# A pre-norm decoder layer on 8 cores: fp16 halves taken before the transposes by ACT and GpSimd, and DVE's preparation work moved away

## The chip, the cores and the metric

The kernel runs on the 8 cores of one Trainium2 chip. The metric is the device time of one execution in microseconds, taken on the slowest core. The batch of 64 is shared out, 8 samples to a core, and each core holds all weights; the cores don't talk to each other. In what follows PE is TensorE, DVE is VectorE, ACT is ScalarE, POOL is GpSimd and SP is the queue that issues the DMAs.

## The reference

Each sample is a row of 128 tokens with 256 features. All weights are float32, and so is the result.

```python
x = x + self_attn(layernorm(x))        # 16 heads of 16, causal, T5 bias of 32 buckets, biases on qkv and proj
x = x + cross_attn(layernorm(x), ctx)  # 16 heads of 16, mask over the 128 context rows
x = x + ffn(layernorm(x))              # FF = 704, silu(gate) * up

def fp4_quant_dequant(x):              # blocks of 16 along the last dim
    scale = max(abs(xb)) / 6, at least 1e-12
    q = _GRID[searchsorted(_MID, abs(xb / scale))] * sign(xb) * scale
# _GRID = 0, 0.5, 1, 1.5, 2, 3, 4, 6; applied to x, to h and to w_gate, w_up, w_down
```

## The kernel before

**The split in halves.** To keep float32's accuracy with fp16 products, every operand is held as two fp16 numbers, a leading half (the value rounded to fp16) and a trailing half (what is left), and each product is three matmuls: leading with leading, leading with trailing, trailing with leading (`PRODUCTS`). Activations need the feature on the partitions, so each row block is transposed on PE first. Before the change such a block goes as float32: two PE transposes of 128x128 (`transpose_rows`, L1750) into one of two PSUM banks called `work0` and `work1`; ACT takes the leading half out of the bank (`take`, L674); DVE takes the trailing half as bank minus leading half (`rest`, L1163) and frees the bank. Six such transposes are made for each sample: `L_xnT` (the first layer norm), `A_ctxT` (the context), `A_attT` (self-attention's rows), `B_yT` (the second layer norm), `C_attT` (cross-attention's rows) and `C_xqT` (the quantised third layer norm). The transposes of the feed-forward's hidden row, `E_hT0` and `E_hT1`, go the same way.

**Stages.** A sample passes through six stages in six steps of a software pipeline: L (first norm, q, k, v, row maxima), A (self-attention and projection), B (cross-attention's scores), C (its values and projection, third norm, quantisation), D (gate and up products, silu), E (down product, result). Step t works on sample t in stage L, t-1 in A and so on; there are 13 steps. Within them four units of four heads each pass through score products on PE, two exponentials on ACT (`probs_hi` in fp16 L710, `probs` in float32 L713), the trailing half of the probabilities on POOL (`probs_lo`, L424), and values on PE (L1839).

**Order and waits.** Every engine's program is a list of calls written out by hand for the whole run (such as `L_xnT(1)`, `max_L0(0)`), and `USES` lists which of the two `work` banks each product takes and in which order. An engine executes its list in order, and waits on counting semaphores.

**Rounding to fp4.** `to_units` (DVE, L1093 to L1101) divides each block of 16 by its scale. `round_constant` (DVE) makes a constant whose addition rounds to the grid: an AND that keeps the exponent bits (L1108), then a maximum and a product (L1111). Adding the constant, subtracting it and multiplying by the scale are three passes over the data, mostly on POOL (`round_units`, `round_batch`, L393 to L415). This is done for the weights in four batches (GATE, UP, TAILS, DOWN) at the start, and for each sample's xq and h.

**Preparation.** The six attention weights are split by ACT (leading, L655) and DVE (`weight_remainder`, L1150). The feed-forward weights are quantised, transposed in nine pieces and split (L1916, L667, L1144). DVE turns the mask into bf16 additive form in `prepare_masks` (L1215 to L1221), which waits for the mask's DMA.

Of the kernel before, what the change touches and what calls it, by code (L numbers as in the profile page):

```python
# [49 lines left out]
FUTURE = -60000.0  # L50
BIAS_ROWS = (0, P // 2)
# [11 lines left out]
USES = ("L.xnT.0.1 L.v.0.1 L.q.0.0 L.k.0.0 L.xnT.1.0 L.mT.0.0 A.ctxT.1.1 L.q.1.0 L.k.1.1 B.k.2.0 L.v.1.1 L.xnT.2.0 "  # L63
# [12 lines left out]
        "E.hT1.10.0 E.down.10.0 C.xqT.10.1 E.hT0.11.1 E.hT1.11.0 E.down.11.0 E.hT0.12.1 E.hT1.12.0 E.down.12.1").split()  # L76


def work_uses():

    uses, used = {}, [0, 0]
    for word in USES:
# [28 lines left out]
def decoder_layer(nc, x, ctx, mask, wqk_a, wv_a, wp_a, bqk_a, bv_a, bp_a, table, wqk_b, wv_b, wp_b,  # L111
# [12 lines left out]
    with ExitStack() as stack:  # L124
# [217 lines left out]
        def _(pool):  # L342
# [135 lines left out]
            def round_h_0(t):  # L478
                round_h(t - 5, 0)
# [2085 lines left out]
```

## Time and profile before

| | us |
|---|---|
| three runs | 323.51, 325.64, 331.66 |
| their median | 325.64 |
| the profiled execution | 324.27 |
| its span on the slowest core (core 7) | 322.5 |
| spans of all cores | 315.0 to 322.5 |
| busy in that span: PE, DVE | 256.2 (79%), 248.7 (77%) |
| busy in that span: POOL, ACT | 187.1 (58%), 149.2 (46%) |

The span runs from a core's first to its last instruction; 1.8 us of the execution lie outside it. Busy times are unions of the records of an engine, so they hold the latency of the last instruction of a burst as well as its work.

### The profile page before, as it was taken

To read this page: it belongs to the slowest core of one execution; us is meant where nothing else is said; L and a number is where in the kernel's file an instruction comes from. 1 tells how busy PE (TensorE), PEld (TensorE's weight loads), DVE (VectorE), ACT (ScalarE), POOL (GpSimd) and SP (SyncE) were. 2 spreads that over 40 slices of the span, in tenths; PEclk is the share of its full clock that TensorE was granted. 3 is DMA by queue.
4 is the path that set the end of the run, shared out by engine and by line. 5 is a ranking of instruction groups with operands and counts; after the bars stand their busy time and mean duration, and the time that the engine had idled before them with its cause. 6 is when DMAs were issued, how large, how long until landed. Compare 5 with 4: busy or idle time off the path is not lost.

```text
span 322.5 us, 7840 instructions; the slowest of 8 cores (315.0 to 322.5 us)
## 1 busy us (share of the span) xinstructions
PE 256.2 (79%) x3114; PEld 174.8 (54%) x3114; DVE 248.7 (77%) x534; ACT 149.2 (46%) x348; POOL 187.1 (58%) x233
## 2 busy tenths in 40 slices
PE   1862386789798999889799988889999897884855
PEld 1530245458566666656577665557666564543432
DVE  3877999888847968886996878679858979739581
ACT  3560143156476566547557554555566443411200
POOL 4015477588867471589548956394675881853500
PEclk9995558576999999999999999999999898858675
DMA  4898000000000000000000000000000000000000
GB/s 112 227 309 245 11 0 0 2 4 0 2 2 2 0 3 2 3 2 0 2 19 2 3 2 18 1 2 2 18 2 3 16 0 2 19 0 1 16 18 17
DMA packets 8635, 8.81 MB, mean 27 GB/s; under 512 B 979, under 2 KB 7700, under 8 KB 8598
## 3 DMA queue, kind: packets, MB, share of 16 engines
q1 hardware_dynamic: 8598, 8.30, 9.1%
q8 instruction: 25, 0.41, 0.5%
q14 instruction: 12, 0.10, 0.1%
HBM read 7.25 MB, written 1.05 MB: 26 GB/s over the span
## 4 chain that ended last, share of the span: by engine, by line
PE 51%; DVE 23%; issue 7%; ACT 6%; SPq 5%; DMA 5%; POOL 2%; DVEq 0%; POOLq 0%; ACTq 0%
PE gu L1858 8%; PE work L1771 6%; PE work L1762 5%; PE scoreT L1824 5%; DMA maskt<-mask 5%; PE pv L1839 4%; PE work L1750 3%; PE score L1784 3%; PE work L1875 3%; PE scoreT L1817 2%; PE score L1793 2%; DVE mlp L1101 2%; DVE negmax_B L1198 2%; DVE hqT L1163 2%; ACT probs L713 1%
## 5 line engine op out<-in xcount | busy, mean ns | idle before, releaser
L424 POOL TENSOR_TENSOR probs_lo<-probs,probs_hi 128x512 f16<-128x512 f32 x64 | 77.2, 1216 | 49.9 <-ACT probs L713 49.9
L710 ACT ACTIVATE probs_hi<-scoreT 128x512 f16<-128x512 f32 x64 | 38.4, 600 | 33.9 <-PE scoreT L1824 33.8
L1858 PE MATMUL gu<-wgu,xqT 128*128 128x352 f16 x180 | 35.2, 336 | 5.2 <-DVE mlp L1192 3.2
L713 ACT ACTIVATE probs<-scoreT 128x512 f32<-128x512 f32 x64 | 38.6, 604 | 0.4 <-POOL probs_lo L424 0.4
L1875 PE MATMUL work<-wd,hqT 128*128 128x256 f16 (+1 forms) x144 | 22.4, 315 | 5.3 <-DVE hqT L1163 5.3
L1858 PEld LDWEIGHTS gu<-wgu,xqT 128*128 128x128 f16 x180 | 17.0, 103 | 16.4 <-DVE mlp L1192 4.5
L1198 DVE TENSOR_REDUCE negmax_B<-score 128x4 bf16<-128x512 f32 x32 | 20.7, 681 | 1.2 <-PE score L1793 1.0
L1875 PEld LDWEIGHTS work<-wd,hqT 128*128 128x128 f16 (+1 forms) x144 | 14.7, 110 | 12.3 <-DVE hqT L1163 6.0
L1198 DVE TENSOR_REDUCE negmax_A<-score 128x4 bf16<-128x512 f32 x32 | 20.8, 682 | 0.5 <-PE score L1793 0.4
L703 ACT ACTIVATE th<-gu 128x176 f32<-128x176 f32 x30 | 9.5, 317 | 17.4 <-PE gu L1858 17.3
L362 POOL TENSOR_TENSOR veps_L<-mv_L,eps 128x1 f32<-128x1 f32 x8 | 2.7, 333 | 25.2 <-DVE mv_L L1156 25.2
L1189 DVE SCALAR_TENSOR_TENSOR th<-th,gu 128x176 f32<-128x176 f32 x30 | 10.0, 332 | 8.7 <-ACT th L703 8.6
L1762 PE MATMUL work<-xnT_A,split_qk_A 128*128 128x128 f16 x192 | 16.3, 237 | 0.0
L674 ACT ACTIVATE hqT<-work 128x256 f16<-128x256 f32 (+1 forms) x16 | 7.6, 492 | 18.6 <-PE work L1867 18.5
L393 POOL TENSOR_TENSOR mlp<-mlp 128x704 f32<-128x704 f32 x7 | 11.7, 1673 | 6.9 <-DVE mlp L1111 6.9
L1824 PE MATMUL scoreT<-qm_A,khl_A 32*128 32x256 f16 x192 | 15.1, 295 | 0.0
L1806 PE MATMUL scoreT<-biasT,ident 128*128 128x512 f16 x32 | 13.2, 412 | 2.3 <-ACT probs L713 2.3
L1839 PEld LDWEIGHTS pv<-vaug_A,probs_hi 128*128 128x128 f16 x256 | 12.4, 98 | 3.6 <-issue 1.7
L1784 PE MATMUL score<-bias_q,identb 128*128 128x512 bf16 x32 | 11.2, 424 | 4.0 <-ACT bias_q L649 2.0
L1762 PEld LDWEIGHTS work<-xnT_A,split_qk_A 128*128 128x128 f16 x192 | 13.8, 107 | 0.4 <-issue 0.3
L1839 PEld LDWEIGHTS pv<-vaug_B,probs_hi 128*128 128x128 f16 x256 | 12.4, 97 | 3.0 <-POOL probs_lo L424 0.8
L1839 PE MATMUL pv<-vaug_B,probs_hi 128*128 128x17 f16 x256 | 13.2, 171 | 0.7 <-POOL probs_lo L424 0.7
(225 smaller groups left out, 738.2 us busy)
## 6 DMA issues: line engine op xcount, KB each, us to landing
out<-outt SPq DMA_DIRECT2D x8, 128.0 KB, 1.7
ctxt<-ctx SPq DMA_DIRECT2D x1, 896.0 KB, 9.8
xt<-x SPq DMA_DIRECT2D x1, 768.0 KB, 7.2
mlp<-w_down SPq DMA_DIRECT2D x1, 704.0 KB, 13.9
mlp<-w_gate SPq DMA_DIRECT2D x1, 640.0 KB, 9.8
mlp<-w_up SPq DMA_DIRECT2D x1, 640.0 KB, 12.7
raw_qk_A<-wqk_a SPq DMA_DIRECT2D x1, 512.0 KB, 5.5
raw_qk_B<-wqk_b SPq DMA_DIRECT2D x1, 512.0 KB, 10.3
```

Of the source, the lines that this page charges most:

```text
L424: nc.gpsimd.tensor_tensor(probs_lo[:, u % 4, :], probs[:, u % 2, :], probs_hi[:, u % 4, :], ALU.subtract).then_inc(sem("probs_lo"), 1)
L710: nc.scalar.activation(probs_hi[:, u % 4, :], scoreT[u % 2][:, :], ACT.Exp).then_inc(sem("probs_hi"), 1)
L713: nc.scalar.activation(probs[:, u % 2, :], scoreT[u % 2][:, :], ACT.Exp).then_inc(sem("probs"), 1)
L1198: nc.vector.tensor_reduce(negmax[OF[s]][:, p, 0:HB], score[p % 2][:, :].rearrange("p (h t) -> p h t", h=HB), AX_X, ALU.max, negate=True).t ...
L1762: last = nc.tensor.matmul(bank[:, c * P:(c + 1) * P], split[OF[s], "qk"][:, wx, k, cols], src[:, sx, k, :], start=(s != "L" and k == 0 and ...
L1771: last = nc.tensor.matmul(bank[:, 0:D], src[:, sx, k, :], w[:, wx, k, :], start=(k == 0 and wx + sx == 0), stop=(k == KT - 1 and (wx, sx) ...
L1784: nc.tensor.matmul(score[p % 2][:, :].rearrange("p (h t) -> p h t", h=HB), identb[:, :], mask_rhs, start=True, stop=False)
L1806: nc.tensor.matmul(bank[:, :], ident16[:, :], biasT[:, 0, HB * p:HB * (p + 1), :], start=True, stop=False)
L1824: last = nc.tensor.matmul(scoreT[p % 2][:, 2 * c * P:2 * (c + 1) * P], khl[s][rows, kp, c, :], qm[s][rows, :, qp, c, :], start=False, stop ...
L1839: last = nc.tensor.matmul(pv[:, head * VW:(head + 1) * VW], pr[:, u % 4, h * P:(h + 1) * P], vaug[s][:, vx, head, :], start=(px + vx == 0) ...
L1858: last = nc.tensor.matmul(bank[:, 0:2 * CW].rearrange("p (a f) -> p a f", a=2), xqT[:, sx, k, :], wgu[:, wx, k, :, c * CW:(c + 1) * CW], s ...
L1875: last = nc.tensor.matmul(bank[:, 0:D], hqT[0:w, sx, k, :], wd[0:w, wx, k, :], start=(k == 0 and wx + sx == 0), stop=(k == FT - 1 and (wx, ...
```

## The change

Six things are altered, and all lists of calls and `USES` are written anew.

1. For the six transposes of a sample the halves are taken before the transpose. ACT writes the leading half from SBUF into a new buffer (`leading_half`, L783 of the changed kernel), POOL the trailing half (`trailing_half`, L398), PE transposes both in fp16, four transposes of 128x128 into one bank (`transpose_halves`, L1891), and ACT copies all 512 fp16 columns out and frees the bank (`take_halves`, L778). DVE has no part in it. `E_hT0` and `E_hT1` stay as they were.
2. The remainders of the six attention weights go to POOL (L434). ACT scales the float32 weights by 64 in place for it (L745); `bp_once` and `ones1` are adapted to the scaled weight.
3. The rounding constant's AND on DVE becomes an absolute value times 2^22+8 on ACT (`magnitude`, L756); DVE keeps one pass, the maximum (`round_limit`, L1307). This holds for the weight batches, xq and h.
4. Of the passes of `round_batch`, UP's product, TAILS' addition and DOWN's addition go from POOL to DVE, and DOWN's product from DVE to POOL.
5. The DMAs stand in another order: the second weight set, w_up and w_down come ahead of the mask, the tails and the rest of ctx come last.
6. The two halves buffers `attTC` and `xqT` lie in `rowf`, which is free by then.

```diff
-        nc.vector.tensor_scalar(c.bitcast(I32), v.bitcast(I32), 0x7F800000, None, ALU.bitwise_and)
-        nc.vector.tensor_scalar(c, c, 1.0, 1.5 * 2 ** 22, ALU.max, ALU.mult).then_inc(sem(f"{name}_c"), 1)
+        nc.vector.tensor_scalar(c, c, ROUND, None, ALU.max).then_inc(sem(f"{name}_c"), 1)
...
+    def magnitude(name, n, v, c):
+        act.wait_ge(sem(f"{name}_y"), n + 1)
+        nc.scalar.activation(c, v, ACT.Abs, scale=ROUND).then_inc(sem(f"{name}_abs"), 1)
+    def leading_half(u, src, ready, value):
+        act.wait_ge(sem(ready), value)
+        nc.scalar.activation(halves[u][:, 0, :], src, ACT.Copy).then_inc(sem(f"{u}_hi"), 1)
+    def trailing_half(u, n, src):
+        pool.wait_ge(sem(f"{u}_hi"), n + 1)
+        nc.gpsimd.tensor_tensor(halves[u][:, 1, :], src, halves[u][:, 0, :], ALU.subtract).then_inc(sem(f"{u}_lo"), 1)
+    def transpose_halves(t, use, src):
+        bank, full = opened(t, use)
+        for x in range(2):
+            for k in range(KT):
+                last = nc.tensor.transpose(bank[:, (x * KT + k) * P // 2:(x * KT + k + 1) * P // 2].bitcast(F16),
+                                           src[:, x, k * P:(k + 1) * P], ident16[:, :])
+        last.then_inc(full, 1)
+    def take_halves(t, use, dst):
+        nc.scalar.activation(dst.rearrange("p x k t -> p (x k t)"), work[n][:, 0:2 * P].bitcast(F16), ACT.Copy)\
+            .then_inc(sem(f"work{n}_free"), 1)
...
-        nc.vector.scalar_tensor_tensor(split[s, w][:, 1, :, :], raw[s, w][:, :, :], WS, split[s, w][:, 0, :, :],
-                                       ALU.mult, ALU.subtract).then_inc(sem(f"w{n}_lo"), 1)
+        nc.gpsimd.tensor_tensor(split[s, w][:, 1, :, :], raw[s, w][:, :, :], split[s, w][:, 0, :, :], ALU.subtract)\
+            .then_inc(sem(f"w{n}_lo"), 1)
+        nc.scalar.activation(raw[s, w][:, :, :], raw[s, w][:, :, :], ACT.Copy, scale=WS).then_inc(sem(f"w{n}_hi"), 1)
...
     def A_attT(t):
-        pe.wait_ge(sem("pv_free"), pv_used(t, "A") + 1)
-        transpose_rows(t, ("A", "attT"), att["A"])
+        pe.wait_ge(sem("attTA_lo"), t - 1 + 1)
+        transpose_halves(t, ("A", "attT"), halves["attTA"])
...
-USES = ("L.xnT.0.1 L.v.0.1 L.q.0.0 L.k.0.0 ...
+USES = ("L.xnT.0.0 L.v.0.0 L.q.0.0 L.k.0.1 ...
```

**DVE around the mask.** In the kernel before, DVE's queue stands like this after the first sample's row maxima; `maskt` to `raw_v_A` are `prepare_masks`, `xnT_A` is the trailing half of sample 1's norm, and the rows on `wamax`, `wscale`, `winv` and `mlp` bring batch UP to units:

```order
L1198 TENSOR_REDUCE negmax_A<-score 128x4 x2
L1215 TENSOR_SCALAR maskt<-maskt 128x1024
L1217 TENSOR_REDUCE seen<-maskt 128x8
L1219 TENSOR_SCALAR seenm<-seen 128x8
L1221 SCALAR_TENSOR_TENSOR raw_v_A<-maskt,seenm 128x1024
L1163 SCALAR_TENSOR_TENSOR xnT_A<-work,xnT_A 128x256
L1093 TENSOR_REDUCE wamax<-mlp 128x80
L1096 TENSOR_SCALAR wscale<-wamax 128x80
L1099 RECIPROCAL winv<-wscale 128x80
L1101 SCALAR_TENSOR_TENSOR mlp<-mlp,winv 128x1280
```

In the changed kernel the same place of DVE's queue reads:

```order
L1388 TENSOR_REDUCE negmax_A<-score 128x4 x2
L1293 TENSOR_REDUCE wamax<-mlp 128x80
L1296 TENSOR_SCALAR wscale<-wamax 128x80
L1299 RECIPROCAL winv<-wscale 128x80
L1301 SCALAR_TENSOR_TENSOR mlp<-mlp,winv 128x1280
L1406 TENSOR_SCALAR maskt<-maskt 128x1024
L1408 TENSOR_REDUCE seen<-maskt 128x8
L1410 TENSOR_SCALAR seenm<-seen 128x8
L1412 SCALAR_TENSOR_TENSOR raw_v_A<-maskt,seenm 128x1024
L1340 SCALAR_TENSOR_TENSOR wgu<-gu,wgu 128x2x256
```

Batch UP has moved ahead of the masks, and the trailing half of `xnT_A` has left this queue.

**POOL in the first steps.** Before the change POOL's queue from the first addition of the projection bias (`xt<-xt,bp`) on is this; `mlp` rows are passes of `round_batch`, `probs_lo` rows are sample 0's probabilities:

```order
L386 TENSOR_TENSOR xt<-xt,bp 128x256
L412 TENSOR_TENSOR mlp<-mlp,wc 128x1280
L415 TENSOR_TENSOR mlp<-mlp,wscale 128x1280
L424 TENSOR_TENSOR probs_lo<-probs,probs_hi 128x512 x2
L409 TENSOR_TENSOR mlp<-mlp,wc 128x1280
```

After it, from the same addition on:

```order
L394 TENSOR_TENSOR xt<-xt,bp 128x256
L434 TENSOR_TENSOR split_qk_B<-raw_qk_B,split_qk_B 128x1024
L434 TENSOR_TENSOR split_v_B<-raw_v_B,split_v_B 128x512
L424 TENSOR_TENSOR mlp<-mlp,wc 128x1280
L427 TENSOR_TENSOR mlp<-mlp,wscale 128x1280
L398 TENSOR_TENSOR halves_ctxT<-ctxt,halves_ctxT 128x256
L394 TENSOR_TENSOR xt<-xt,bp 128x256
L442 TENSOR_TENSOR probs_lo<-probs,probs_hi 128x512
L398 TENSOR_TENSOR halves_xnT<-xn,halves_xnT 128x256
L394 TENSOR_TENSOR xt<-xt,bp 128x256
L442 TENSOR_TENSOR probs_lo<-probs,probs_hi 128x512
```

Weight remainders and trailing halves now stand ahead of and between sample 0's probabilities. The remainders of `raw_v_A`, `raw_qk_A`, `raw_p_A` and `raw_p_B` stand earlier still.

**POOL at the last sample.** The last sample's three rounding passes on `xq` before the change, and what follows them:

```order
L393 TENSOR_TENSOR xqy<-xqy,xc 128x256
L396 TENSOR_TENSOR xqy<-xqy,xc 128x256
L399 TENSOR_TENSOR xq<-xqy,xscale 128x256
L393 TENSOR_TENSOR mlp<-mlp 128x704
L396 TENSOR_TENSOR mlp<-mlp 128x704
```

And after it; `rowf` is where the halves of `xq` lie:

```order
L405 TENSOR_TENSOR xqy<-xqy,xc 128x256
L408 TENSOR_TENSOR xqy<-xqy,xc 128x256
L411 TENSOR_TENSOR xq<-xqy,xscale 128x256
L398 TENSOR_TENSOR rowf<-xq,rowf 128x256
L405 TENSOR_TENSOR mlp<-mlp 128x704
L408 TENSOR_TENSOR mlp<-mlp 128x704
```

One more pass on POOL stands between the quantised row and PE's transpose of it.

## Rows read from the trace of the kernel before

**Rows 1.** Busy time of each engine in four stretches of the span, core 7.

```profile
core 7: us, PE busy (x) PEld busy (x) DVE busy (x) ACT busy (x) POOL busy (x), PEclk, DMA share, GB/s
...
28.00:60.00 32.00, 16.75 (x168) 11.32 (x165) 28.74 (x33) 8.04 (x18) 23.36 (x19) 0.61 0.11 34
60.00:118.00 58.00, 51.06 (x659) 35.26 (x658) 45.61 (x92) 33.09 (x78) 42.20 (x52) 0.88 0.01 2
118.00:260.00 142.00, 129.22 (x1768) 91.94 (x1766) 114.20 (x273) 79.54 (x191) 91.80 (x111) 0.99 0.02 6
260.00:322.50 62.50, 44.35 (x315) 26.75 (x313) 40.79 (x94) 15.33 (x38) 24.41 (x28) 0.76 0.03 10
```

**Rows 2.** TensorE's waits between 28 and 60 us: total, times, longest.

```profile
PE work L1847 <- DVE xnT_A L1163: 9.6, 1, 9.6
PE score L1793 <- DVE khl_A L1163: 3.1, 1, 3.1
```

**Rows 3.** Chain that ended last, 28 to 60 us: start, us, what.

```profile
17.66 14.87 DMA maskt<-mask
...
46.12 2.94 DVE mlp L1101
...
53.43 3.29 DVE split_p_B L1150
```

**Rows 4.** Timeline of DVE: the first and the fourth result.

```profile
166.08 0.42 DVE L1264 SCALAR_TENSOR_TENSOR outt<-work,x 128x256 f32<-128x256 f32 x1
...
255.42 0.41 DVE L1264 SCALAR_TENSOR_TENSOR outt<-work,x 128x256 f32<-128x256 f32 x1
```

**Rows 5.** Groups of instructions on DVE: busy us, mean ns, then idle before.

```profile
L1108 DVE TENSOR_SCALAR mlp<-mlp 128x704 int32<-128x704 int32 x8 | 4.4, 550 | 0.0
...
L1150 DVE SCALAR_TENSOR_TENSOR split_p_B<-raw_p_B,split_p_B 128x512 f16<-128x512 f32 x1 | 3.4, 3376 | 0.0
...
L1163 DVE SCALAR_TENSOR_TENSOR attT_A<-work,attT_A 128x256 f16<-128x256 f32 x8 | 3.4, 420 | 1.6 <-ACT attT_A L674 1.4
...
L1108 DVE TENSOR_SCALAR xc<-xqy 128x256 int32<-128x256 int32 x8 | 2.4, 294 | 0.3
...
L1150 DVE SCALAR_TENSOR_TENSOR split_qk_A<-raw_qk_A,split_qk_A 128x1024 f16<-128x1024 f32 x1 | 1.2, 1226 | 1.0 <-ACT split_qk_A L655 1.0
...
L1150 DVE SCALAR_TENSOR_TENSOR split_p_A<-raw_p_A,split_p_A 128x512 f16<-128x512 f32 x1 | 0.7, 692 | 0.0
```

**Rows 6.** The same view of ACT.

```profile
L674 ACT ACTIVATE attT_A<-work 128x256 f16<-128x256 f32 x8 | 3.1, 390 | 6.3 <-PE work L1750 6.3
...
L649 ACT ACTIVATE bias_q<-score 128x512 bf16<-128x512 f16 x4 | 2.3, 591 | 0.0
...
L655 ACT ACTIVATE split_qk_A<-raw_qk_A 128x1024 f16<-128x1024 f32 x1 | 1.1, 1075 | 0.0
...
L655 ACT ACTIVATE split_p_A<-raw_p_A 128x512 f16<-128x512 f32 x1 | 0.6, 622 | 0.0
```

**Rows 7.** The same view of POOL.

```profile
L424 POOL TENSOR_TENSOR probs_lo<-probs,probs_hi 128x512 f16<-128x512 f32 x64 | 77.2, 1216 | 49.9 <-ACT probs L713 49.9
...
L386 POOL TENSOR_TENSOR xt<-xt,bp 128x256 f32<-128x256 f32 x8 | 6.2, 781 | 0.2 <-ACT xn L661 0.2
...
L412 POOL TENSOR_TENSOR mlp<-mlp,wc 128x1280 f32<-128x1280 f32 x2 | 5.8, 2878 | 0.0
```

**Rows 8.** Timeline of TensorE: four f16 transposes, then two f32 ones.

```profile
20.32 0.40 PE L1902 MATMUL score<-ident,biasT 128*128 128x128 f16 x4 [0.96 <-ACT bias_q L649]
...
162.81 0.44 PE L1750 MATMUL work<-ident,ctxt 128*128 128x128 f32 x2
```

**Rows 9.** Timelines of POOL and TensorE: last sample, quantised row to gate product.

```profile
295.93 0.62 POOL L399 TENSOR_TENSOR xq<-xqy,xscale 128x256 f32<-128x256 f32 x1
...
298.23 1.94 PE L1858 MATMUL gu<-wgu,xqT 128*128 128x352 f16 x6 [0.94 <-DVE xqT L1163]
```

**Rows 10.** Timeline of POOL while DVE worked on split_p_B.

```profile
53.30 2.88 POOL L412 TENSOR_TENSOR mlp<-mlp,wc 128x1280 f32<-128x1280 f32 x1
```

More of the change, by code:

```diff
@@ L896, in _ @@
             exps_B1(3)
+            A_attT(3)
+            ax_once(3)
             L_v(3)
-            A_attT(3)
             exps_B2(3)
             exps_B3(3)
+            xqTh_once(3)
+            L_mT(3)
+            take_piece(8)
+            B_k(4)
+            exps_A0(4)
             C_xqT(3)
-            take_piece(8)
-            L_mT(3)
-            exps_A0(4)
+            exps_A1(4)
+            attTCh_once(4)
             D_tanh_0(4)
             normalise_A(3)
-            B_k(4)
+            L_xnT(4)
+            yTh_once(3)
+            D_tanh_1(4)
+            exps_A2(4)
             B_yT(4)
-            exps_A1(4)
-            L_xnT(4)
-            D_tanh_1(4)
+            D_tanh_2(4)
+            C_attT(4)
             B_q(4)
-            C_attT(4)
-            D_tanh_2(4)
-            exps_A2(4)
-            normalise_L(5)
+            B_v(4)
+            xnTh_once(5)
             exps_A3(4)
+            L_q(4)
             D_tanh_3(4)
-            B_v(4)
-            L_q(4)
             L_k(4)
             B_mT(4)
+            normalise_L(6)
             exps_B0(4)
             exps_B1(4)
+            ax_once(4)
+            A_ctxT(4)
+            L_v(4)
+            attTAh_once(4)
             exps_B2(4)
-            L_v(4)
-            A_ctxT(4)
             exps_B3(4)
+            xqTh_once(4)
             A_attT(4)
+            L_xnT(5)
+            ah_once(4)
             C_xqT(4)
+            xnTh_once(6)
             L_mT(4)
-            L_xnT(5)
+            ctxTh_once(5)
             D_tanh_0(5)
+            attTCh_once(5)
             exps_A0(5)
@@ L962, in _ @@
             exps_A0(6)
+            B_k(6)
             D_tanh_0(6)
             normalise_A(5)
-            B_k(6)
+            yTh_once(5)
             exps_A1(6)
+            B_v(6)
+            L_xnT(6)
+            attTCh_once(6)
             D_tanh_1(6)
             B_yT(6)
-            L_xnT(6)
+            exps_A2(6)
+            D_tanh_2(6)
+            C_attT(6)
             B_q(6)
-            C_attT(6)
-            D_tanh_2(6)
-            exps_A2(6)
-            B_v(6)
+            xnTh_once(7)
+            exps_A3(6)
             E_hT0(6)
-            exps_A3(6)
             E_hT1(6)
+            B_mT(6)
             L_q(6)
-            B_mT(6)
+            L_k(6)
             D_tanh_3(6)
+            attTAh_once(6)
+            ax_once(6)
             exps_B0(6)
             exps_B1(6)
-            L_k(6)
+            A_ctxT(6)
             exps_B2(6)
             A_attT(6)
-            A_ctxT(6)
+            L_v(6)
             exps_B3(6)
-            L_v(6)
-            normalise_L(7)
+            xqTh_once(6)
+            ah_once(6)
             L_mT(6)
             C_xqT(6)
+            ctxTh_once(7)
             exps_A0(7)
@@ L1528, in _ @@
             B_q(4)
-            C_attT(4)
+            B_v(4)
             max_B0(4)
             max_B1(4)
-            D_gated_2(4)
             C_residual(4)
@@ L1988, in values_A1, with A_ctxT @@
                 probs_times_v(t, "A", 1)
+            def A_ctxT(t):
+                pe.wait_ge(sem("ctxT_lo"), t - 1 + 1)
+                transpose_halves(t, ("A", "ctxT"), halves["ctxT"])
             def values_A2(t):
@@ L2155, in _ @@
             B_k(2)
             values_A3(1)
+            L_v(1)
             maxima_L01(1)
-            L_v(1)
+            L_xnT(2)
             open_maxima_L23(1)
             maxima_L23(1)
-            L_xnT(2)
+            B_v(2)
+            A_ctxT(2)
+            L_mT(1)
+            open_maxima_B01(2)
             A_attT(1)
+            scores_A01(2)
             A_proj(1)
-            B_v(2)
-            L_mT(1)
             transpose_piece(2)
-            A_ctxT(2)
-            scores_A01(2)
@@ L2237, in _ @@
             values_B0(3)
-            maxima_L23(3)
+            B_k(4)
+            values_B1(3)
+            L_mT(3)
             transpose_piece(8)
-            A_proj(3)
+            open_scores_A01(4)
+            scores_A01(4)
             C_xqT(3)
-            values_B1(3)
-            open_scores_A01(4)
-            L_mT(3)
-            scores_A01(4)
+            values_B2(4)
+            L_xnT(4)
             open_maxima_B01(4)
+            values_B3(4)
             D_gate_up_0(4)
-            B_k(4)
@@ L2291, in _ @@
             D_gate_up_0(5)
-            L_xnT(5)
             scores_A01(5)
+            D_gate_up_1(5)
             B_k(5)
-            D_gate_up_1(5)
-            open_maxima_B01(5)
             open_scores_A23(5)
+            C_attT(5)
             scores_A23(5)
-            C_attT(5)
+            values_A0(5)
+            C_proj(5)
+            D_gate_up_2(5)
+            B_v(5)
+            open_scores_B01(5)
+            values_A1(5)
+            values_A2(5)
+            L_q(5)
+            D_gate_up_3(5)
```

1142 lines of the change are left out of this document (609 added, 533 removed), and 24 rows, old and new, of the table USES.

## The prediction

> **What bounds the kernel now.** I read the busy time by stretches first, then who kept PE waiting, then the chain of waits, then the costs by group. The run has three parts, and no one engine bounds all of them.
>
> The preparation, up to the first gate product at about 118 us, has a stretch from 28 to 60 us in which DVE is busy 28.74 of 32 us and PE only 16.75 [rows 1]. The two longest of PE's waits there, 9.6 and 3.1 us, end on a trailing half written by DVE [rows 2]. The 9.6 us are worth a look: `L_mT(0)` needs a `work` bank, and the half that would free it stands on DVE behind `prepare_masks`. The chain of waits in this stretch goes over the mask's DMA, which lands at 32.5 us, and then over DVE without a gap, split_p_B with 3.29 us among its pieces [rows 3]. PE's granted clock there is 0.61 of full; from 60 to 118 us PE is busy 51.06 of 58.
>
> With all stages filled, 118 to 260 us, PE is busy 129.22 of 142 us (91%), DVE 114.20 (80%), POOL 91.80 (65%), ACT 79.54 (56%) [rows 1]. The first and the fourth result are 89.3 us apart, so a period is 29.8 us [rows 4]. A period thus holds PE 27.1, DVE 24.0, POOL 19.3 and ACT 16.7 us, and PE stands still 2.7 us.
>
> The drain, from 260 us on, has PE busy 44 and DVE 41 of 62.5 us [rows 1]: few samples are left, and their latency counts.
>
> **The change part by part: the work.** DVE loses 48 trailing halves at 0.42 (20.2 us), the ANDs on h (8 at 0.55) and xq (8 at 0.29) with 6.8 together, those on the weights (about 3), and six weight remainders of 0.69 (512 columns, undisturbed) to 3.38 us, 8.8 in all [rows 5]. It gains some 2 us by the exchanged weight passes. Sum -37, so 248.7 becomes about 212.
>
> ACT gains a leading half from SBUF 48 times. 512 columns take 0.62 and 1024 take 1.08, so 256 take about 0.40. Its copies out of PSUM grow from 256 columns (0.39) to 512 (0.59 on the nearest row, fp16 in PSUM) [rows 6]. Together 48 x 0.60 = 29 us; scaling the weights adds 4.6; the absolute values, by the same slope, 0.79 for h, 0.40 for xq and about 4.6 for the weights, 14. Sum +48, to 197 us.
>
> POOL gains 48 trailing halves. No row has that shape. Half of the 512-column remainder's 1.22 is 0.61; the float32 addition of 256 columns takes 0.78; I take 0.67, since the line through 0.78 and 2.88 (1280 columns) has a fixed part [rows 7]. That is 32 us (29 to 37). The weight remainders are 4 x 1.2 and 2 x 2.2, 9 us. The exchanged passes take 4 off. Sum +37, to about 224.
>
> PE makes four fp16 transposes where it made two float32 ones: 0.40 against 0.44 us at full clock [rows 8]. At most 2 us over the run; I count nothing. The bank is freed after ACT alone, which shortens its hold by the DVE step.
>
> **The preparation: -8 us.** From DVE's chain between 28 and 60 us go three weight remainders (3.4, 1.6, 1.2), two trailing halves (0.8) and UP's AND (0.8), 7.8 in all. UP's way to units now runs ahead of the masks, where DVE waited 2.4 us for the DMA. So DVE would allow -10. `L_mT(0)` no longer waits for DVE, so sample 0's scores can come some 8 us earlier. What is late next is POOL: 23.4 us busy in the stretch [rows 1], to which five halves (3.4) and two remainders (some 3) come and from which UP's product (2.5) goes, about 27; POOL's early idle hides the other four remainders. With 27 of work POOL can't pass the stretch in less, so I take -7, not -10. From 60 to 118 us POOL's 42.2 grow by twelve halves (8.0) less 1.6 to 48.6 of 58, and DVE's 45.6 fall; PE's 7 us of idle time give back 1. Ends of this term: 0, if POOL's queue takes the whole of it, and -15, if also half of PE's idle from 60 us goes and the clock of 0.61 rises because PE pauses less. For the mask I assume the same landing, as about 1 MB of loads still stand behind it.
>
> **The full pipeline: -3 us.** DVE falls by 6 x 0.42 + 0.55 + 0.29 = 3.4 to 20.6 us a period, POOL rises by 4.0 to 23.3, ACT by 6 x 0.60 + 1.2 = 4.8 to 21.5; PE stays at 27 and is the bound. Only its 2.7 us of idle time can be won. Against that each of the six transposes has a longer way: ACT 0.40 and POOL 0.67 ahead of it and 0.2 more behind, less DVE's 0.42, makes +0.9 with the handoffs. Most of these lie off the path, as PE's list has other products between. I take 0.6 us a period back, over 4.8 periods 3. Ends: -10, and +8, if POOL's in-order queue shows (below).
>
> **The drain: +2 us.** Here the longer way counts. From the last quantised row's end (296.55) to its first gate product (298.23) there are 1.7 us now [rows 9]; they become 2.6. C_attT pays the same 0.9, and ACT's absolute value 0.2 more than the AND: 2.0 for the last sample, about 1 for the one before it; a lighter DVE gives 1 back. Ends: 0 and +5.
>
> **A rule to weigh.** split_p_B took 3.38 us on DVE where the same shape alone took 0.69 [rows 5], and during it POOL ran a subtraction of 2.88 us from 53.30 on [rows 10]. The two hinder each other. The Trainium skill (SBUF — State Buffer, "SBUF: two separate sides") puts it as an exclusive lock: a DVE instruction with two SBUF inputs, or in a two-port mode, and a GpSimd instruction block each other for a whole instruction. On this row the trace agrees. The change takes such instructions from DVE and gives POOL 54 more; with the rule as the stronger force the third rival comes nearer.
>
> **The sum.** -8 - 3 + 2 = -9 on the profiled execution's 324.3 (span 322.5 and 1.8 around it) gives 315.3. The profiled execution lies 1.4 below the median of 325.6; I forecast 315.
>
> **Rivals.** (1) DVE was the bound nearly everywhere, PE's clock rises with fewer pauses: -15 - 7 + 1 gives 303. For it: the chain in the preparation is all DVE. Against: PE is already at 91% from 118 us on.
> (2) POOL takes DVE's place in the preparation: -3 there, -1 in the full pipeline, +3 in the drain, so 323. For it: sample 0's probabilities now stand behind remainders and halves in POOL's queue, and the estimate has POOL full from 28 us on. Against: POOL idled before that for want of those very probabilities.
> (3) Slower: POOL's queue becomes the bound of the full pipeline. Its 23.3 us a period become 26 if four of its instructions a period are each held for a whole DVE pass (0.69 for 512 columns [rows 5]). An in-order queue at 26 of 30 us makes PE wait at its six halves; 0.3 us at each is 1.8 a period. Over 4.8 periods +8.5, with -6 in the preparation and +4 in the drain +6.5: 331. It decides from about 0.2 us of PE idle per transpose on, where the preparation's gain is eaten up. Against it: POOL now spends a third of the time waiting.
> (4) That a transfer bounds the start: if the mask came 3 us later, UP's units (3.9 us) would cover it; worth 1 us, inside the range.
>
> **How the numbers follow.** Forecast 0.60 (308 to 320), rival 1 0.10, rival 2 0.20, rival 3 0.10. The range 302 to 326 leaves out some of rivals 1 and 3. A measurement tells about 2% from no change, that is below 319.1 or above 332.2. Faster takes the forecast but for 0.05 and rival 1, 0.65; same takes rival 2, that 0.05 and half of rival 3, 0.30; slower the other half, 0.05.
>
> **What would show it.** Right: the first gate product at about 110 us instead of 118; DVE's busy time near 212, POOL's near 224, ACT's near 197; no wait of PE for DVE before `L_mT(0)`; results about 29.2 us apart; the last quantised row to its gate product 2.6 us. Wrong: PE waiting for POOL's halves more than 0.2 us apiece in the full pipeline, POOL's instructions longer on average than now, the gain of the preparation missing at 118 us or lost again by the first result (166 us now).

## The result, and the profile after

The changed kernel takes 334.34 us (median of four runs), the kernel before 324.88 in the same session: ratio 1.030, interval 1.026 to 1.034. It is slower. The forecast of 315, its range of 302 to 326 and its sign were wrong; the time lies near the third rival's 331.

The profiled core's span grew from 322.5 to 331.7 us. The busy time of the four stretches [rows 1 for before]:

```profile
core 2: us, PE busy (x) PEld busy (x) DVE busy (x) ACT busy (x) POOL busy (x), PEclk, DMA share, GB/s
28.00:60.00 32.00, 23.02 (x246) 15.06 (x248) 28.05 (x39) 18.45 (x39) 29.74 (x28) 0.73 0.10 30
60.00:118.00 58.00, 48.50 (x694) 33.20 (x691) 37.92 (x78) 38.23 (x86) 45.72 (x61) 0.94 0.01 2
118.00:260.00 142.00, 123.39 (x1645) 85.51 (x1649) 97.43 (x221) 91.25 (x211) 97.85 (x124) 0.96 0.02 6
260.00:331.70 71.70, 48.62 (x416) 30.66 (x412) 39.10 (x88) 24.75 (x55) 33.41 (x37) 0.81 0.02 8
```

From 28 to 60 us PE works 6.3 us more than before, as hoped. From 118 to 260 us it works 5.8 us less at a slightly lower granted clock (0.96 against 0.99), though DVE has 17 us less to do there. PE's waits between 28 and 60 us [rows 2 for before] no longer hold the 9.6 us. The transpose that waited for it, `L_mT(0)`, started at 37.84 us and now starts at 29.62, the 8 us that I had forecast. It still waits 3.4 us for DVE, now for the row maxima, which DVE starts only behind an addition of 3.29 us (shown below):

```profile
PE work L1989 <- DVE negmax_A L1388: 3.4, 1, 3.4
PE pv L1981 <- POOL probs_lo L442: 2.1, 1, 2.1
```

The chain of waits of this stretch [rows 3] has left DVE and runs over POOL's queue up to 42 us:

```profile
26.93 2.36 POOL split_v_B L434
29.29 2.86 POOL mlp L424
...
32.21 2.31 POOL mlp L427
...
36.42 1.17 POOL xt L394
37.59 1.11 POOL probs_lo L442
```

How much of the 8 us POOL's queue lets through shows at sample 0's first probabilities. Before the change ACT starts them at 41.80 us and POOL their trailing half at 42.47:

```profile
41.80 0.59 ACT L713 ACTIVATE probs<-scoreT 128x512 f32<-128x512 f32 x1
```

```profile
42.47 3.20 POOL L424 TENSOR_TENSOR probs_lo<-probs,probs_hi 128x512 f16<-128x512 f32 x2 [6.30 <-ACT probs L713]
```

Now ACT is 8.7 us earlier, and POOL only 4.9, as it first works off what stands ahead in its list:

```profile
33.09 0.59 ACT L821 ACTIVATE probs<-scoreT 128x512 f32<-128x512 f32 x1
```

```profile
37.55 1.16 POOL L442 TENSOR_TENSOR probs_lo<-probs,probs_hi 128x512 f16<-128x512 f32 x1
```

The results in DVE's timeline, first, fourth, fifth, sixth, eighth [rows 4 for the first and fourth before]:

```profile
166.03 0.42 DVE L1457 SCALAR_TENSOR_TENSOR outt<-work,x 128x256 f32<-128x256 f32 x1 [1.13 <-PE work L2017]
...
255.57 0.42 DVE L1457 SCALAR_TENSOR_TENSOR outt<-work,x 128x256 f32<-128x256 f32 x1
...
287.77 0.41 DVE L1457 SCALAR_TENSOR_TENSOR outt<-work,x 128x256 f32<-128x256 f32 x1
...
313.21 0.42 DVE L1457 SCALAR_TENSOR_TENSOR outt<-work,x 128x256 f32<-128x256 f32 x1
...
329.08 0.43 DVE L1457 SCALAR_TENSOR_TENSOR outt<-work,x 128x256 f32<-128x256 f32 x1 [2.37 <-PE work L2017]
```

And the fifth and sixth of the kernel before, which were not among its rows:

```profile
279.97 0.41 DVE L1264 SCALAR_TENSOR_TENSOR outt<-work,x 128x256 f32<-128x256 f32 x1
...
299.08 0.42 DVE L1264 SCALAR_TENSOR_TENSOR outt<-work,x 128x256 f32<-128x256 f32 x1
```

With the first gate product (118.0 us before, 113.8 now, first start of its group of 180) the loss splits up: 4.2 us won by then; from there to the fourth result 141.8 us against 137.4, 4.4 lost; from the fourth result to the end 76.1 against 67.1, 9.0 lost. -4.2 + 4.4 + 9.0 = +9.2, the growth of the span. Between the fourth result and the sixth alone lie 57.6 us instead of 43.7.

The 4.4 us are not a slower period. From the first result to the fourth there are 89.5 us against 89.3, so a period is 29.8 us in both kernels. Nearly all of the 4.4 is lost ahead of that, between the first gate product and the first result: 52.2 us against 48.1. The split holds on every core: 51.1 to 52.4 against 48.0 to 48.1 us up to the first result, 88.5 to 90.1 against 89.2 to 89.4 up to the fourth, and 55.8 to 57.6 against 43.4 to 44.0 from the fourth to the sixth. Only the gain at the first gate product is less sure, since the cores of the kernel before reach it between 112.7 and 118.4 us and those of the changed one between 112.5 and 114.7 (medians 117.3 and 113.8). In the stretch where the loss begins POOL's work rises from 27.0 to 35.2 us, and the granted clock is 0.93 instead of 1.00. Before, on core 7:

```profile
118.00:166.10 48.10, 44.03 (x599) 31.08 (x598) 39.09 (x98) 28.65 (x70) 26.97 (x35) 1.00 0.01 2
```

After, on core 2:

```profile
113.80:166.00 52.20, 43.81 (x558) 30.27 (x561) 36.88 (x82) 33.22 (x77) 35.15 (x51) 0.93 0.01 2
```

Some of the costliest new or altered groups on DVE, ACT and POOL [rows 5 to 7 for before]:

```profile
L1425 DVE TENSOR_SCALAR xqy<-x,mv_C,rstd_C 128x256 f32<-128x256 f32 x8 | 5.8, 722 | 0.4 <-POOL rstd_C L375 0.3
```

```profile
L756 ACT ACTIVATE mlp<-mlp 128x704 f32<-128x704 f32 x8 | 6.4, 795 | 4.4 <-DVE mlp L1301 4.3
L778 ACT ACTIVATE attT_A<-work 128x512 f16<-128x512 f16 x8 | 4.9, 609 | 1.1 <-PE work L1891 1.1
...
L783 ACT ACTIVATE halves_attTA<-att_A 128x256 f16<-128x256 f32 x8 | 3.4, 420 | 2.9 <-DVE att_A L1397 2.9
```

```profile
L442 POOL TENSOR_TENSOR probs_lo<-probs,probs_hi 128x512 f16<-128x512 f32 x64 | 76.8, 1209 | 14.8 <-ACT probs L821 14.7
...
L398 POOL TENSOR_TENSOR halves_yT<-xn,halves_yT 128x256 f16<-128x256 f32 x8 | 5.4, 669 | 3.5 <-ACT halves_yT L783 3.5
```

POOL's idle time before `probs_lo` fell from 49.9 us to 14.8: a reserve is gone. PE's four fp16 transposes take 0.40 us as their like did [rows 8], and a weight remainder on POOL that met an addition on DVE took 2.41 us where its like took 1.15, as DVE's had done beside POOL [rows 10]:

```profile
26.88 2.41 POOL L434 TENSOR_TENSOR split_v_B<-raw_v_B,split_v_B 128x512 f16<-128x512 f32 x1
```

```profile
24.98 3.29 DVE L1328 TENSOR_TENSOR mlp<-mlp,wc 128x1280 f32<-128x1280 f32 x1
```

What an in-order queue does is to be seen at 289 us. The seventh sample's quantised row `xq` is done at 289.93 and ACT's leading half of it at 290.38, yet its trailing half starts only at 291.51, since h's rounding of another sample stands in between. PE has stood still since 288.85, and 1.1 of its 3.38 us are this delay:

```profile
289.31 0.62 POOL L411 TENSOR_TENSOR xq<-xqy,xscale 128x256 f32<-128x256 f32 x1
289.89 1.67 POOL L405 TENSOR_TENSOR mlp<-mlp 128x704 f32<-128x704 f32 x1
291.51 0.67 POOL L398 TENSOR_TENSOR rowf<-xq,rowf 128x256 f16<-128x256 f32 x1
```

```profile
292.23 0.61 PE L1891 MATMUL work<-ident,rowf 128*128 128x128 f16 x4 [3.38 <-POOL rowf L398]
```

For the last sample, where nothing stands in between, the row takes 2.5 us to its gate product, from 307.73 to 310.23 [rows 9 for before]:

```profile
307.11 0.62 POOL L411 TENSOR_TENSOR xq<-xqy,xscale 128x256 f32<-128x256 f32 x1
```

```profile
310.23 1.07 PE L2000 MATMUL gu<-wgu,xqT 128*128 128x352 f16 x6 [0.69 <-ACT xqT L778]
```

### The profile page after: what moved, and what is told of

Same layout as the page of the kernel before. It is cut to its first block, busy times and chain, and to the rows that moved or that the text cites. A ratio compares the mean times of both kernels' runs of the same rounds, so it can differ in the third digit from the quotient of the medians.

```text
span 331.7 us, 8077 instructions; the slowest of 8 cores (328.5 to 331.7 us)
## 1 busy us (share of the span) xinstructions
PE 256.3 (77%) x3200; PEld 173.0 (52%) x3210; DVE 221.1 (67%) x462; ACT 192.5 (58%) x422; POOL 224.2 (68%) x285
## 4 chain that ended last, share of the span: by engine, by line
PE 40%; DVE 22%; POOL 18%; ACT 11%; issue 6%; DMA 1%; POOLq 0%; SPq 0%; DVEq 0%; ACTq 0%
PE gu L2000 6%; PE work L1913 5%; PE work L2017 4%; PE work L1904 4%; POOL probs_lo L442 4%; PE scoreT L1966 3%; PE pv L1981 3%; PE score L1926 3%; PE work L1891 2%; DVE negmax_A L1388 2%; PE score L1935 2%; POOL mlp L424 2%; PE work L2009 2%; PE scoreT L1951 2%; DVE negmax_B L1388 2%
## 5 line engine op out<-in xcount | busy, mean ns | idle before, releaser
L442 POOL TENSOR_TENSOR probs_lo<-probs,probs_hi 128x512 f16<-128x512 f32 x64 | 76.8, 1209 | 14.8 <-ACT probs L821 14.7
L2000 PE MATMUL gu<-wgu,xqT 128*128 128x352 f16 x180 | 33.6, 325 | 4.8 <-DVE mlp L1382 3.4
L1981 PE MATMUL pv<-vaug_A,probs_hi 128*128 128x17 f16 x256 | 13.7, 172 | 6.6 <-POOL probs_lo L442 6.5
L771 ACT ACTIVATE hqT<-work 128x512 f16<-128x512 f32 (+1 forms) x16 | 7.6, 491 | 17.4 <-PE work L2009 17.3
L398 POOL TENSOR_TENSOR halves_attTA<-att_A,halves_attTA 128x256 f16<-128x256 f32 x8 | 5.7, 713 | 16.0 <-ACT halves_attTA L783 16.0
L1904 PE MATMUL work<-xnT_A,split_qk_A 128*128 128x128 f16 x192 | 15.4, 231 | 0.0
L1353 DVE SCALAR_TENSOR_TENSOR khl_B<-work,khl_B 128x256 f16<-128x256 f32 x8 | 3.4, 425 | 16.6 <-ACT khl_B L771 16.6
L1966 PE MATMUL scoreT<-qm_A,khl_A 32*128 32x256 f16 x192 | 14.0, 281 | 0.0
L1966 PE MATMUL scoreT<-qm_B,khl_B 32*128 32x256 f16 x192 | 13.7, 277 | 0.0
```

Of the source, the lines that this page charges most:

```text
L442: nc.gpsimd.tensor_tensor(probs_lo[:, u % 4, :], probs[:, u % 2, :], probs_hi[:, u % 4, :], ALU.subtract).then_inc(sem("probs_lo"), 1)
L1904: last = nc.tensor.matmul(bank[:, c * P:(c + 1) * P], split[OF[s], "qk"][:, wx, k, cols], src[:, sx, k, :], start=(s != "L" and k == 0 and ...
L1966: last = nc.tensor.matmul(scoreT[p % 2][:, 2 * c * P:2 * (c + 1) * P], khl[s][rows, kp, c, :], qm[s][rows, :, qp, c, :], start=False, stop ...
L1981: last = nc.tensor.matmul(pv[:, head * VW:(head + 1) * VW], pr[:, u % 4, h * P:(h + 1) * P], vaug[s][:, vx, head, :], start=(px + vx == 0) ...
L2000: last = nc.tensor.matmul(bank[:, 0:2 * CW].rearrange("p (a f) -> p a f", a=2), xqT[:, sx, k, :], wgu[:, wx, k, :, c * CW:(c + 1) * CW], s ...
```

## The experiments

Each ratio is to the kernel before, with its interval; the changed kernel's is 1.030 (1.026 to 1.034).

### Undoing or doing one part

In these kernels calls are added to or taken out of the lists at the times at which the traces show their data ready. The lists are otherwise kept, and so fit less well: a loss can be the lists' own.

**e1**: all six transposes in float32 again, in the changed kernel.

```diff
-                pe.wait_ge(sem("yT_lo"), t - 2 + 1)
-                transpose_halves(t, ("B", "yT"), halves["yT"])
+                pe.wait_ge(sem("A_xn"), t - 1)
+                transpose_rows(t, ("B", "yT"), xn2[:, t % 2, :])
```

> The changed kernel with its own order, in which all six transposes go as float32 again: no leading half on ACT and no trailing half on POOL ahead of them, the trailing half on DVE behind them (placed in DVE's queue where the changed kernel's trace has ACT's copy done), xn, xn2, att and xq doubled so that no buffer is overwritten early. Theory Q (the longer way through the in-order queues of ACT and POOL costs in the full pipeline and the drain): DVE back near 241 us busy, and the time falls by 8 or more from 334, to 326 or less, with the first gate product still at about 114 us. Theory O (the newly written order is what costs): the time stays within 3 us of 334. Theory M (the absolute value on ACT costs): stays within 3 us of 334 too.

Measured: 1.066 (1.061 to 1.070). **e2**: the rounding constants of weights, xq and h by DVE's AND again, ACT's magnitudes out.

```diff
-            ax_once(3)
...
+                nc.vector.tensor_scalar(c.bitcast(I32), v.bitcast(I32), 0x7F800000, None, ALU.bitwise_and)
```

> The changed kernel with only the rounding constant undone: DVE makes the AND and the product again for the weight batches, xq and h, ACT has no absolute value. Theory M: the hop to ACT and its wait cost a large part of the loss, and the time falls by 4 us or more, to 330 or less. Theory Q: 1 to 2 us either way, since DVE has room and ACT loses 0.8 and 0.4 us instructions per sample: 331 to 335. Theory O: the same as Q.

Measured: 1.049 (1.030 to 1.068). **e3**: the six kinds of halves in the kernel before.

```diff
-                transpose_rows(t, ("B", "yT"), xn2[:, t % 2, :])
+                transpose_halves(t, ("B", "yT"), halves["yT"])
```

> The kernel before with its own order, to which only the six halves are added (leading half on ACT where its source is ready in the trace of before, trailing half on POOL 0.4 us later, DVE's trailing half taken out), buffers doubled as in the first. Theory Q: slower than before by 5 us or more (330 or more), although DVE loses 20 us, with the loss after 118 us. Theory O: not slower than before, 318 to 326.

Measured: 1.121 (1.111 to 1.131). **e4**: only the attention weights' remainders on POOL, in the kernel before.

```diff
-                nc.vector.scalar_tensor_tensor(split[s, w][:, 1, :, :], raw[s, w][:, :, :], WS, split[s, w][:, 0, :, :],
+                nc.gpsimd.tensor_tensor(split[s, w][:, 1, :, :], raw[s, w][:, :, :], split[s, w][:, 0, :, :], ALU.subtract)
```

> The kernel before with its own order, in which only the remainders of the six attention weights go to POOL (with ACT's scaling in place). Theory Q: the preparation's gain of the changed kernel comes from such moves: the first gate product 3 to 6 us before 118, and the end 1 to 5 us earlier than before, 320 to 324. Theory O: the preparation's gain comes from the new order and not from this: 324 to 328. If POOL's queue were the bound even there, it is slower than before.

Measured: 1.000 (0.995 to 1.004), with the first gate product 1.4 us earlier. The cores of the kernel before differ by more than these 1.4 us at that point. e1 (346.1 us) and e2 (344.0) came out slower than any of the theories had them. What follows from the four: the weights alone explain neither gain nor loss. Halves put into the old lists cost 38 us, taken out of the new ones another 12. So the new lists are made for the new work, and no run of this kind can say what the work costs by itself. The next ones keep every list and every wait as they are and make single instructions short.

### Making single costs short, all lists kept

**e5** to **e8**: GpSimd's trailing halves, ScalarE's leading halves, both, and ScalarE's magnitudes on 8 columns instead of 256 or 704 from the third use on.

```diff
-                nc.gpsimd.tensor_tensor(halves[u][:, 1, :], src, halves[u][:, 0, :], ALU.subtract)
+                w = 8 if n >= 2 else D
+                nc.gpsimd.tensor_tensor(halves[u][:, 1, 0:w], src[:, 0:w], halves[u][:, 0, 0:w], ALU.subtract)
```

> The changed kernel with the same lists of instructions and the same waits on every engine, but GpSimd's subtraction of the trailing half takes 8 of 256 columns from the third use of each kind on (the trailing halves are left out there, so the product's inputs are wrong). That takes some 0.6 us off each of about 46 instructions of 0.67 to 0.88 us, about 28 us of GpSimd's busy time. Theory P (GpSimd's in-order queue bounds the full pipeline): the 8 us behind 118 us come back, 326 (323 to 328). Theory L (the longer chain of leading half, trailing half and transposes on the way to each product): about half of them, 329 to 331. Theory O (the new order of the instructions and the number of handovers cost it, not how long the new instructions take): 333 to 335.

> The changed kernel with the same lists and waits, but ScalarE's cast of the leading half takes 8 of 256 columns from the third use of each kind on (the rest of the leading halves is left out). About 0.25 us off each of 46 instructions of some 0.42 us. Theory P: 333 to 335, as ScalarE is not the bound. Theory L: a third to a half of the loss comes back, 330 to 332. Theory O: 333 to 335.

> Both shortenings in one kernel. Theory P: as GpSimd's alone, 326. Theory L: the sum of the two, 324 to 328. Theory O: no lower than 331; then the same order with nearly free halves is still slower than the kernel before.

> The changed kernel with the same lists and waits, but ScalarE's magnitude for the rounding constant takes 8 columns from the third use on for the attention rows and for h (the rest of the constants is left out; those of the weights stay). It takes 0.2 us off 6 instructions of 256 columns and 0.4 to 0.5 us off some 60 of the h blocks. Theory A (ScalarE's magnitude, ahead of the copies that TensorE waits for, costs the time): 328 to 331. All other theories: 333 to 335.

Measured: e5 1.006 (1.003 to 1.009), e6 1.024 (1.017 to 1.031), e7 1.005 (1.002 to 1.008), e8 1.022 (1.015 to 1.028). Taken as differences of ratios, 7.7 of the 9.6 us come back with POOL's halves short. ACT's two parts come to 1.9 us (e6) and 2.6 us (e8), and their intervals overlap the changed kernel's, so neither is shown to be worth anything; added to the short halves (e7, and e12 below) they give no more than e5. That speaks against the latency of the way to the transposes, which e5 and e6 both shorten. I had expected 46 short halves and 28 us off POOL in e5; it was 36, and 18.1 us.

**e9** and **e10** do e5 for some kinds only; **e11** leaves the halves whole and halves the probabilities' remainders; **e12** adds the magnitudes to e7.

```diff
+                w = 8 if n >= 2 and u in ('attTA', 'yT', 'attTC', 'xqT') else D
...
+                w = 8 if n >= 2 and u in ('xnT', 'ctxT') else D
...
+                w = 2 * P if k >= 8 else 4 * P
+                nc.gpsimd.tensor_tensor(probs_lo[:, u % 4, 0:w], probs[:, u % 2, 0:w], probs_hi[:, u % 4, 0:w],
```

> As the run in which all of GpSimd's trailing halves are short (327.4 us, 7 below the changed kernel), but only for the four kinds that are made just ahead of their transposes: attTA, yT, attTC, xqT (about 24 instructions, some 16 us of GpSimd's time). Theory L (latency on the way to the transposes): nearly all of the 7 us, 327 to 329. Theory P (GpSimd's queue, whose busy time counts wherever it lies): in proportion to the time taken off, 4 us, 329.5 to 331.

> Only the two kinds whose rows are there long ahead of their transposes: xnT and ctxT (about 12 instructions of 0.8 us, some 9 us of GpSimd's time). Theory L: nothing, 333 to 335. Theory P: in proportion, 331 to 332.5.

> The trailing halves at full length, but GpSimd's remainder of the probabilities takes 256 of 512 columns from the ninth on (half of the remainders are left out): 0.5 us off each of 56 instructions, as much of GpSimd's time as all the trailing halves together. Theory P: as with the short trailing halves, 326 to 329. Theory L (only what lies between a row and its transposes counts): 332 to 335. A time under 326 would say that these remainders are on the path themselves, more than the new instructions are.

> ScalarE's leading halves, GpSimd's trailing halves and ScalarE's magnitudes of rows and h all short. The run with both halves short is still 2 us slower than the kernel before (327.6 against 325.4), though its first gate product comes 7 us earlier. If what is left were the magnitudes on ScalarE: 322 to 325. If it is the order of the instructions and the number of handovers: 326 to 328, and the last eight output rows still take 159 us from first to last against 154 in the kernel before.

Measured, with POOL's busy time in the profiled span (224.2 us in the changed kernel). The gain is the changed kernel's ratio less the run's, times 324.88 us:

| run | ratio | POOL busy | off POOL | gained |
|---|---|---|---|---|
| e5, all halves | 1.006 (1.003 to 1.009) | 206.1 | 18.1 | 7.7 |
| e9, late kinds | 1.018 (1.015 to 1.022) | 212.4 | 11.8 | 3.6 |
| e10, early kinds | 1.019 (1.016 to 1.022) | 217.8 | 6.4 | 3.5 |
| e11, probabilities | 1.004 (1.001 to 1.007) | 197.1 | 27.1 | 8.3 |

This decides it against theory L, which gave e9 nearly all of e5's gain and e10 and e11 nothing. The early kinds' rows lie ready long before their transposes: in step 5 POOL starts the half of `ctxT` at 147.63 us, and its transposes are copied out from 162.2 on. Making them short gains as much as the late kinds do, with half the time taken off. The probabilities' remainders, which the change never touched, gain what all halves do. What costs is time in POOL's queue, 0.3 to 0.55 us for each us; where in the queue it is saved does matter, as the early kinds give nearly twice as much for a us as the late ones. The results say when it costs: e11 takes 48.2 us from the first gate product to the first result, as the kernel before did, 87.6 from the first result to the fourth, and 74.9 from there to the end, where the kernel before takes 67.1. One thing isn't separated: DVE's busy time fell too, by 1.4 us in e5 and 5.6 in e11, since DVE's passes meet shorter instructions of POOL (see the last section). e12 gave 1.005 (1.001 to 1.008), no better than e5, as the expectation about the order of the instructions had it.

**e16** is e11's edit in the kernel before.

> The kernel before with GpSimd's remainders of the probabilities cut to 256 of 512 columns from the ninth on, as in the run on the changed kernel that gave 7 us (half of the remainders are left out). If GpSimd's queue became a bound only through the change: 323.5 to 325.5. If it bounded the kernel before as much: 317 to 320.

Measured: 0.997 (0.994 to 1.001), with POOL's busy time down from 187.1 to 159.7 us. The group there, and in e11:

```profile
L425 POOL TENSOR_TENSOR probs_lo<-probs,probs_hi 128x256 f16<-128x256 f32 x56 | 37.4, 672 | 56.5 <-ACT probs L714 56.3
```

```profile
L443 POOL TENSOR_TENSOR probs_lo<-probs,probs_hi 128x256 f16<-128x256 f32 x56 | 39.6, 710 | 25.4 <-ACT probs L822 25.1
```

27.4 us off POOL are worth nearly nothing in the kernel before (0.9 us, inside the interval), and 27.1 us are worth 8.3 in the changed one. The queue became a bound through the change.

### The rest: the order of the lists

With the halves and the magnitudes of rows and h short from the third use on, e12's results still come late. Its fourth and sixth:

```profile
252.01 0.42 DVE L1463 SCALAR_TENSOR_TENSOR outt<-work,x 128x256 f32<-128x256 f32 x1
...
306.11 0.42 DVE L1463 SCALAR_TENSOR_TENSOR outt<-work,x 128x256 f32<-128x256 f32 x1
```

54.1 us lie between them, against 43.7 before; e5 has 54.1 and e11 54.5. In the changed lists stage C of step 9 (sample 6's attention row, its projection and its addition to `x`) stands later, behind `D_gate_up_3(9)` on PE. `divide_B(9)` to `C_residual(9)` takes 9.8 us, 2.9 before. **e13** moves it ahead, **e14** does so with e5's halves, **e15** moves it back in the kernel before, **e17** also moves what follows it (`C_quantise(9)`, the row's rounding and halves).

```diff
 PE
+            C_attT(9)
             B_yT(9)
             D_gate_up_2(9)
+            C_proj(9)
             B_q(9)
             E_hT0(9)
             D_gate_up_3(9)
-            C_attT(9)
-            C_proj(9)
```

> The changed kernel with one row moved: in step 9, TensorE's C_attT and C_proj stand behind D_gate_up_1 and D_gate_up_2 instead of behind D_gate_up_3, and the copy on ScalarE, the trailing half on GpSimd and C_residual on VectorE move with them; nothing else. In the changed kernel the attention row of the seventh element is divided at 268.6 and its projection is added at 278.4, 9.8 us later; in the kernel before 261.4 and 264.3. Theory S (the new order of the lists costs the rest of the loss, by holding this row, and behind it the quantised row, the last values and the last element): 4 to 7 us come back, 328 to 331. Theory H (the number of handovers, in any order, costs it): 333 to 335.

> The same move, and GpSimd's trailing halves short as in the run that gave 327.4 (they are left out but for 8 columns). Theory S: the two causes add up, 321 to 324, under the kernel before. Theory H: 327 to 328, as without the move.

> The reverse in the kernel before: in step 9 C_attT and C_proj stand behind D_gate_up_3, where the changed kernel has them, and their copies and C_residual move with them. Theory S: 4 to 8 us slower than the kernel before, 329 to 334. Theory H: 325 to 327.

> The kernel with stage C's attention row of step 9 moved ahead (337.7 against the changed kernel's 334.3), and now the rest of that chain with it: on VectorE C_quantise(9) stands ahead of the maxima instead of behind them, and the magnitude, the row's rounding on GpSimd and both halves of the quantised row move up with it. Theory S (the lists' order holds the last elements back through this chain): 328 to 332, and the sixth output row within 54 us of the fourth instead of 58. Theory H (no order of this part gives it back): 334 to 338.

Measured: e13 1.036 (1.028 to 1.043), e14 1.018 (1.014 to 1.023), e15 1.012 (1.005 to 1.019), e17 1.037 (1.033 to 1.040). In e15 fourth to sixth result grew from 43.7 to 46.9 us, and the run lost some 4 us. But the early place gives the changed kernel nothing back, and e14 is 4 us slower than e5 (1.018 against 1.006). The move costs in either direction (e14, e15), so e15 doesn't show that it is the late place that is dear, and not the break in a list made for other times. In e13 the addition comes 5.1 us earlier (278.69 to 273.56) and the quantisation only 0.7 us earlier (281.28 to 280.60), as VectorE's list has the maxima ahead of the quantisation:

```profile
273.56 0.41 DVE L1418 SCALAR_TENSOR_TENSOR x<-work,x 128x256 f32<-128x256 f32 x1
...
276.87 1.28 DVE L1388 TENSOR_REDUCE negmax_B<-score 128x4 bf16<-128x512 f32 x2
279.39 1.29 DVE L1388 TENSOR_REDUCE negmax_B<-score 128x4 bf16<-128x512 f32 x2 [1.24 <-PE score L1935]
280.60 0.40 DVE L1425 TENSOR_SCALAR xqy<-x,mv_C,rstd_C 128x256 f32<-128x256 f32 x1
```

In e17 the quantisation starts at 277.96 instead of 281.28, and the sixth result still comes 57.9 us after the fourth. Theory S, as I put it on one row, has fallen for the changed kernel. That the rest of the loss lies with the lists at all is argued and not shown: it is what remains in e12, and two rivals remain there as well. ACT's copies out of PSUM are still 512 columns wide, 0.60 us where 256 took 0.39, and the number of handovers is that of the changed kernel. No run took either away by itself. Stage A shows the lag earlier: sample 7's self-attention is added at 258.79 before, at 263.52 now and at 258.31 in e12, which won 5.8 us at the first gate product. Which places in the new lists hold the last samples back, if it is the lists, stays open.

**e18** looks for the relief of POOL with nothing left out: DVE writes the early kinds' trailing halves.

```diff
-                nc.gpsimd.tensor_tensor(halves[u][:, 1, :], src, halves[u][:, 0, :], ALU.subtract).then_inc(sem(f"{u}_lo"), 1)
+                nc.vector.tensor_tensor(halves[u][:, 1, :], src, halves[u][:, 0, :], ALU.subtract).then_inc(sem(f"{u}_lo"), 1)
```

> The changed kernel, nothing left out: VectorE subtracts the trailing halves of xnT and ctxT (all but the first) in GpSimd's place, at the points of time where GpSimd ended them; xn has two buffers for that. It takes 12 us off GpSimd and puts some 6 us on VectorE. Making the same halves short on GpSimd gave 3 us. Theory P (GpSimd's queue is what costs, VectorE has room): 331 to 333. If VectorE has no more room than GpSimd: 334 to 337.

Measured: 1.042 (1.037 to 1.046), slower than either theory had it. POOL's busy time fell by 8.9 us, DVE's rose by 9.2. I had priced the subtraction at 0.4 us and it took twice that:

```profile
L1452 DVE TENSOR_TENSOR halves_ctxT<-ctxt,halves_ctxT 128x256 f16<-128x256 f32 x8 | 6.4, 804 | 0.0
```

The places of the moved calls may cost as well; this wasn't separated. No version tried is measurably faster than the kernel before.

## Why the prediction was wrong, point by point

**The preparation (-8).** Right in sign, about half in size: -4.2 at the first gate product, and gone at the first result (166.1 before, 166.0 now), which I had named as the sign of a wrong forecast. The step from DVE to POOL was seen: I wrote that POOL is late next at 27 us of 32. It is 29.74. I had counted five halves and two remainders beside the old work, but left the chain short: `probs_lo` now stands behind all of it, and of the 8.7 us that the scores are earlier it passes on 4.9. The sign "no wait of PE for DVE before `L_mT(0)`" didn't come either (3.4 us). With the halves short the first gate product comes at 111.5 (e5).

**The full pipeline (-3).** This step failed, in two ways. I forecast 0.6 us back in each period, from a lighter DVE. The period stayed at 29.8 us: between the first and the fourth result DVE has 59.4 us of work instead of 71.6, and PE's idle time went from 8.4 to 9.2 us. And I had no term for the filling of the pipeline, where 4.1 us were lost before the first result by the load on POOL's queue (e11 takes all of it back); from the first gate product to the fourth result the measure is +4.4, inside my end of +8. I priced the halves by the latency of their way and let PE's other products cover most of it. The runs show that the latency was hardly the price (e7 like e5, e10 like e9) but the load on an in-order queue was. At 97.85 of 142 us POOL looks free by a third; its idle time was the slack of `probs_lo`.

**The drain (+2).** This term was mis-sized most: +9.0, outside its ends of 0 and 5. The piece that I worked out is right: last quantised row to gate product 2.5 us, forecast 2.6. But I took the drain for one sample's latency, where three samples still share the queues and the lists. About 3.5 of the 13.9 us between the fourth and sixth result go with POOL's time (57.6 to 54.1 in e5); the rest stays with short instructions (e12). I put it to the lists, but found no single place; ACT's wider copies and the handovers weren't tested, and the cause of this part stays open.

**Busy times.** POOL 224.2 (forecast 224), ACT 192.5 (197), PE 256.3 (as before) were met, and so were the single prices: 0.67 for a half on POOL undisturbed, 0.42 on ACT, 0.61 for the copy. DVE has 221.1 instead of 212: its remaining passes grew longer (below). A forecast of busy times met this well still said nothing of the time.

**The third rival** came near the time (331) and named the queue. Its mechanism holds by half: POOL's queue is the cause of most of the loss, but not because its instructions got longer. `probs_lo` took 1216 ns before and 1209 after [rows 7]. Nor did the queue become the bound of the full pipeline: the period didn't grow by 1.8 us but stayed, and between 118 and 260 us PE's waits for POOL's halves are two, 0.5 us together, not 0.3 us at each. Its split, -6, +8.5 and +4, put too much in the full pipeline and too little in the drain, so that the sum came out near is in part luck. I gave it only 0.10, since I argued from POOL's waiting time, which was waiting for ACT's exponentials and not room to be filled. Rivals 1, 2 and 4 fell by the total.

## What to carry to other kernels

An engine's idle share is room only if its queue may be late. Before work goes to an engine with an in-order queue, look at what its idle time waits for and who waits for the next result. Price a load by what a us on that queue costs, which is found by making another instruction of the same queue short with all lists kept: 27 us off gained nothing that could be measured before this change and 8 after it. Lists written for one set of instructions don't price another set, so part-by-part undoing misleads here (+12, +38 us). Shortening in place keeps the lists, though it also relieves whatever the short instruction stood in the way of. And split a run at its events before naming a stage: from the first to the fourth result, with the pipeline full, nothing was lost here.

## What the hardware showed that I had not expected

**The cost of two engines at once fell on the other one.** I had weighed the lock between DVE and POOL for POOL's sake. The mean of POOL's `probs_lo` stayed; DVE's float32 pass on the layer norm of stage C took 405 ns on average before, 722 in the changed kernel and 537 in e11. Before, none of the eight passes ran beside an instruction of POOL. In the changed kernel three did and took 1.13, 1.38 and 1.23 us, the other five some 0.41; in e11 the three took 0.66, 0.86 and 0.75 us. In e18 one subtraction of 128x256 with both inputs in SBUF took from 0.41 to 1.38 us. One of the longest, and POOL's remainder beside it, 1.81 us where the mean is 1.2:

```profile
230.25 1.38 DVE L1452 TENSOR_TENSOR halves_ctxT<-ctxt,halves_ctxT 128x256 f16<-128x256 f32 x1
```

```profile
229.53 1.81 POOL L442 TENSOR_TENSOR probs_lo<-probs,probs_hi 128x512 f16<-128x512 f32 x1
```

The Trainium skill (SBUF — State Buffer, "SBUF: two separate sides") has a DVE instruction with two SBUF inputs and a GpSimd instruction block each other for a whole instruction; this pair agrees with it, as DVE's subtraction ends at 231.63, 0.3 us behind POOL's.

**A short GpSimd instruction is not free.** The subtraction on 8 columns took 202 ns on POOL and 669 on 256 columns: from the two, 1.9 ns a column and about 0.19 us ahead of it. In e5 the 36 short ones kept 8 us on POOL. ScalarE's cast took 211 ns on 8 columns and 420 on 256.
